# Four image loops written out, and a routed expert layer with another second layer, other gate transposes and another order

### What is the reference?

```python
def _L0_ffn_ref(features, router_w1, router_b1, router_w2, router_b2, expert_w1, ..., expert_b3):
    E, D, H, TOP_K = (6, 64, 64, 2)
    rh = jax.nn.relu(features @ router_w1 + router_b1)
    expert_logits = jax.nn.softmax(rh @ router_w2 + router_b2, axis=-1)
    top_w, top_i = jax.lax.top_k(expert_logits, TOP_K)
    routing_weights = jax.nn.softmax(top_w, axis=-1)
    h1 = jax.nn.relu(jnp.einsum('bsd,edh->bseh', features, expert_w1) + expert_b1)
    h2 = jax.nn.relu(jnp.einsum('bseh,ehf->bsef', h1, expert_w2) + expert_b2)
    expert_out = jnp.einsum('bsef,efo->bseo', h2, expert_w3) + expert_b3
    sel = jnp.take_along_axis(expert_out, top_i[:, :, :, None], axis=2)
    return jnp.sum(sel * routing_weights[..., None], axis=2)
...
h = _L0_tok_ref(x, L0_tok_W)
h = h + _L0_attn_ref(_layernorm(h, axis=-1), ...)
h = h + _L0_ffn_ref(_layernorm(h, axis=-1), ...)
h = h + _L1_attn_ref(_layernorm(h, axis=-1), ...)
h = h + _L1_ffn_ref(_layernorm(h, axis=-1), ...)
```

### What does the change do?

In the token, linear, routed and softmax stages the hardware loops over images become Python loops, so that the instructions of every image are written out. In the routed stage a second-layer block becomes one matmul with a 128-column block-diagonal weight in place of two with 64 columns side by side (the off-diagonal zeros are in the packed weights already). The gates' tile is widened from 38 to 128 columns and turned by a transpose in place of a matmul with the identity. First layers 0 and 1 and second layer 0 of the next image move from the head of the image into the tail of the image before, on TensorE and on ScalarE; for image 0 they stand ahead of the loop.

```diff
@@ -204,7 +204,7 @@
             @block.sync
             def _(sp):
                 sp.dma_start(rf[:, :], tok_w).then_inc(rf_in, 16)
-                with sp.Fori(0, B // U) as i:
+                for i in range(B // U):
                     for u in range(U):
                         b = i * U + u
 
...
@@ -389,7 +389,7 @@
 
 
             body(None, 0, 1)
-            with engine.Fori(0, B // R - 1) as i:
+            for i in range(B // R - 1):
                 for half in range(2):
                     q = i * R + U * half
                     body(q, q + U, half)
@@ -613,7 +613,7 @@
         rT = st.sb("rT", [33, S])
         route = st.sb("route", [P, 8, NT, E6])
         best = st.sb("best", [P, 8, NT])
-        gates = st.sb("gates", [P, NT, GR])
+        gates = st.sb("gates", [P, NT, P])
         gT = st.sb("gT", [GR, S], F32R)
         h1 = st.sb("h1", [P, 2, 512])
         h2 = st.sb("h2", [P, E6, 512])
@@ -636,7 +636,7 @@
 
         def each_image(engine, body):
 
-            with engine.Fori(0, B // U - 1) as i:
+            for i in range(B // U - 1):
                 for u in range(U):
                     body(i * U + u, u, True, True)
             body(B - 2, 0, True, False)
@@ -680,18 +680,14 @@
                     k, p = q * NB + j, blocks[j][1]
                     pe.wait_ge(h2_sb.sem, h2_sb.before(k, 2))
                     pe.wait_ge(h1_sb.sem, h1_sb.now(k))
-                    for e in range(2):
-                        last = nc.tensor.matmul(ps_2[64 * e:64 * e + 64, j % 2, :],
-                                                tw.wt("ew2", lo=P * p + 64 * e, n=64), h1[:, j % 2, :],
-                                                start=True, stop=True, tile_position=(0, 64 * e))
-                    last.then_inc(h2_mm.sem, 1)
+                    nc.tensor.matmul(ps_2[:, j % 2, :], tw.wt("ew2", lo=P * p, n=P), h1[:, j % 2, :],
+                                     start=True, stop=True).then_inc(h2_mm.sem, 1)
 
                 def gates_t(q):
 
                     pe.wait_ge(gate.sem, gate.now(q))
                     for t in range(NT):
-                        last = nc.tensor.matmul(ps_x[0:GR, P * t:P * t + P], gates[:, t, :], tw.ct("ident"),
-                                                start=True, stop=True)
+                        last = nc.tensor.transpose(ps_x[:, P * t:P * t + P], gates[:, t, :], tw.ct("ident"))
                     last.then_inc(gT_mm.sem, 1)
 
                 def spread(q, j):
@@ -723,9 +719,6 @@
                     last.then_inc(o_tr.sem, 1)
 
                 def body(q, u, front, norm):
-                    first_layer(q, u, 0)
-                    first_layer(q, u, 1)
-                    second_layer(q, 0)
                     first_layer(q, u, 2)
                     second_layer(q, 1)
                     gates_t(q)
@@ -744,11 +737,16 @@
                         router_hidden(q + 1, 1 - u)
                     second_layer(q, 5)
                     spread(q, 3)
+                    if front:
+                        first_layer(q + 1, 1 - u, 0)
                     spread(q, 4)
                     if front:
                         router_logits(q + 1)
+                        first_layer(q + 1, 1 - u, 1)
                     spread(q, 5)
                     third_layer(q)
+                    if front:
+                        second_layer(q + 1, 0)
                     outputs_t(q)
 
                 prime(pe, [x_mm, r_mm, l_mm, gT_mm, h1_mm, h2_mm, b_mm, o_mm, o_tr])
@@ -757,6 +755,9 @@
                 tokens_t(0, 0)
                 router_hidden(0, 0)
                 router_logits(0)
+                first_layer(0, 0, 0)
+                first_layer(0, 0, 1)
+                second_layer(0, 0)
                 each_image(pe, body)
 
             @block.scalar
@@ -803,9 +804,6 @@
                     nc.scalar.copy(o[:, :], ps_o[:, :]).then_inc(o_sb.sem, 1)
 
                 def body(q, u, front, norm):
-                    first_relu(q, 0)
-                    first_relu(q, 1)
-                    second_relu(q, 0)
                     first_relu(q, 2)
                     second_relu(q, 1)
                     gates_high(q)
@@ -821,9 +819,12 @@
                         router_hidden(q + 1)
                     second_relu(q, 5)
                     if front:
+                        first_relu(q + 1, 0)
+                        first_relu(q + 1, 1)
                         router_exp(q + 1)
                     outputs(q)
                     if front:
+                        second_relu(q + 1, 0)
                         best_exp(q + 1)
                     if norm:
                         ln.square(act, q + 2, u)
@@ -836,7 +837,10 @@
                 ln.square(act, 1, 1)
                 tokens_high(0, 0)
                 router_hidden(0)
+                first_relu(0, 0)
+                first_relu(0, 1)
                 router_exp(0)
+                second_relu(0, 0)
                 best_exp(0)
                 each_image(act, body)
 
@@ -982,7 +986,7 @@
         def each_image(engine, body):
 
             body(0, 0, 3, True)
-            with engine.Fori(0, (B - 4) // U) as i:
+            for i in range((B - 4) // U):
                 for u in range(U):
                     body(i * U + u + 1, (u + 1) % U, 3, False)
             for q in range(B - 3, B):
```

More of the change, by code:

```diff
@@ L250, in token_major @@
                     last.then_inc(tr_mm.sem, 1)
-                with pe.Fori(0, B // U) as i:
+                for i in range(B // U):
                     for u in range(U):
@@ L264, in _ @@
                 nc.scalar.copy(wt[:, :, :], ps_h[:, 0, 0, :].rearrange("p (o k) -> p k o", k=8)).then_inc(fold_sb, 1)
-                with act.Fori(0, B // U) as i:
+                for i in range(B // U):
                     for u in range(U):
@@ L275, in _ @@
                 prime(dve, [h_out])
-                with dve.Fori(0, B // U) as i:
+                for i in range(B // U):
                     for u in range(U):
```

### What did one profiled run look like?

One profiled execution on the slowest core, in us unless ns is written; L12 is line 12 of the kernel. 1 busy time (PEld: TensorE's weight loads), 2 busy tenths in 40 slices (PEclk: granted clock), 3 DMA queues, 4 the chain that ended last, 5 costly groups with the idle time before them and its releaser, 6 DMA issues.

```text
span 3968.2 us, 65994 instructions
## 1 busy us (share of the span) xinstructions
PE 3508.8 (88%) x25468; PEld 1892.0 (48%) x25468; DVE 2600.4 (66%) x4041; ACT 2000.5 (50%) x2844; POOL 1285.1 (32%) x1924
## 2 busy tenths in 40 slices
PE   8877788885999997599999999999999999999994
PEld 5367444433555554344444444444444444444442
DVE  0156355544555443588888888888888888888882
ACT  0033344441333332266666666666666666666662
POOL 0023211101111111224444544445444454444545
PEclk9955699995999997699999999999999999999996
DMA  6300000000000000222212221222221222222210
GB/s 246 136 0 0 1 0 0 0 0 0 1 0 0 0 0 8 41 41 42 42 34 41 44 44 35 38 44 41 44 39 35 42 44 41 39 39 41 42 31 6
DMA packets 64239, 131.28 MB, mean 33 GB/s; under 512 B 38233, under 2 KB 38361, under 8 KB 61913
## 3 DMA queue, kind: packets, MB, share of 16 engines
q1 hardware_dynamic: 63979, 127.73, 14.8%
HBM read 38.48 MB, written 4.19 MB: 11 GB/s over the span
## 4 chain that ended last, share of the span: by engine, by line
PE 37%; DVE 12%; ACT 6%; issue 4%; POOL 1%; SPq 0%; DMA 0%; POOLq 0%; DVEq 0%
PE exp_ps_o L1662 11%; PE exp_ring L1646 9%; DVE exp_neg_max L1956 7%; PE exp_ring L1623 6%; ACT exp_probs L1840 5%; PE exp_ps_m L1693 3%; PE exp_ring L1635 2%; PE exp_ps_m L1749 1%; PE exp_ps_m L1715 1%; PE exp_ps_m L1677 1%; DVE exp_oT L1981 1%; PE exp_ps_m L1710 1%; DVE exp_q_lo L1993 1%; ACT exp_fT L1875 1%; PE exp_ps_m L1725 1%
## 5 line engine op out<-in xcount | busy, mean ns | idle before, releaser
L1956 DVE TENSOR_REDUCE exp_neg_max<-exp_ring 128x2 f32<-128x1024 f32 (+3 forms) x1536 | 1448.8, 953 | 299.4 <-PE exp_ring L1635 194.5
L1840 ACT ACTIVATE exp_probs<-exp_ring 128x1024 f32<-128x1024 f32 (+3 forms) x1536 | 1226.2, 809 | 663.2 <-PE exp_ring L1646 654.6
L2193 POOL TENSOR_SCALAR_AFFINE_SELECT exp_probs<-exp_probs 128x256 f32<-128x256 f32 x1024 | 417.7, 409 | 1217.3 <-ACT exp_probs L1840 1212.3
L1646 PE MATMUL exp_ring<-exp_q,exp_k 64*128 64x512 f32 (+3 forms) x3072 | 717.7, 444 | 50.0 <-DVE exp_neg_max L1956 43.2
L1623 PE MATMUL exp_ring<-exp_k,exp_q 63*128 63x512 f32 (+3 forms) x3072 | 605.0, 379 | 98.8 <-ACT exp_probs L1840 74.1
L1662 PE MATMUL exp_ps_o<-exp_probs,exp_v 128*32 128x512 f32 (+3 forms) x6144 | 667.0, 506 | 3.8 <-POOL exp_probs L2193 3.0
L1646 PEld LDWEIGHTS exp_ring<-exp_q,exp_k 64*128 64x128 f32 x3072 | 305.9, 185 | 637.9 <-DVE exp_neg_max L1956 308.1
L1623 PEld LDWEIGHTS exp_ring<-exp_k,exp_q 63*128 63x128 f32 x3072 | 307.2, 189 | 201.7 <-ACT exp_probs L1840 126.2
L1635 PE MATMUL exp_ring<-exp_masks 64*128 64x128 bf16 x4096 | 309.1, 224 | 0.0
L1198 DVE TENSOR_REDUCE att_neg_max<-att_ps_s 128x1 f32<-128x1024 f32 x128 | 156.4, 1222 | 139.1 <-PE att_ps_s L1036 138.2
L1060 PE MATMUL att_ps_o<-att_probs,att_v 128*65 128x512 f32 x512 | 237.8, 592 | 0.0
(11 more groups left out here) (302 smaller groups left out, 5027.9 us busy)
## 6 DMA issues: line engine op xcount, KB each, us to landing
tok_x<-x SPq DMA_DIRECT2D x16, 2176.0 KB, 8.4
exp_q<-exp_q_hi SPq DMA_DIRECT2D x512, 64.0 KB, 2.4
exp_k<-exp_k_hi SPq DMA_DIRECT2D x128, 128.0 KB, 2.4
exp_q<-exp_q_lo SPq DMA_DIRECT2D x256, 64.0 KB, 2.3
exp_k<-exp_k_lo SPq DMA_DIRECT2D x128, 64.0 KB, 2.4
exp_live<-exp_sees SPq DMA_DIRECT2D x256, 32.0 KB, 2.0
exp_q<-exp_m_rows SPq DMA_DIRECT2D x256, 4.0 KB
out<-exp_o SPq DMA_DIRECT2D x16, 256.0 KB, 2.7
```

The source lines that it names most:

```text
L1646: last = nc.tensor.matmul(slot[:, e, 0:w], k_in[n][64 * e:64 * e + 64, P * kb:P * kb + P], q_in[n][j][64 * e:64 * e + 64, q0:q0 + w], star ...
L1840: nc.scalar.activation(probs[:, step % 3, 2 * j:2 * j + 2, 0:w], ring[(2 * p) % 3][:, :, 0:w], ACT.Exp, scale=float(DH) ** 0.5).then_inc(s ...
L1956: nc.vector.tensor_reduce(neg_max[:, c, 2 * j:2 * j + 2, qb], ring[(2 * p + 1) % 3][:, :, 0:w], axis=AX_X, op=ALU.max, negate=True).then_i ...
L2193: nc.gpsimd.affine_select(block, block, pattern=[[0, 2], [1, P]], base=0, channel_multiplier=-1, compare_op=ALU.is_ge, fill=zero).then_inc ...
```

### What were the times without the change?

| what | before |
|---|---|
| median of 3 runs | 3975.14 us (3973.4 to 3994.14) |
| profiled execution, its own time | 3969.85 us |
| span of the profile | 3968.2 us |
| TensorE matmul busy | 3508.8 us (88%) |
| VectorE / ScalarE / GpSimd busy | 2600.4 / 2000.5 / 1285.1 us |
| mean granted TensorE clock of the span | 0.918 |
| linear attention, 320 to 345 us: TensorE busy, granted clock | 19.63 of 25 us, 0.50 |
| routed layer, 820 to 845 us: TensorE busy, granted clock | 21.69 of 25 us, 1.00 |
| routed layer, 745 to 770 us: TensorE busy, granted clock | 22.32 of 25 us, 0.86 |
| softmax attention, 1020 to 1045 us: TensorE busy, granted clock | 24.77 of 25 us, 1.00 |

### What happened to the run time?

Run time went down by 1.0%.

The changed kernel takes 3933.93 us, the median of six runs (3923.34 to 3940.59), against 3975.23 us for the kernel before, also of six runs. The ratio is 0.9896 with a 95% interval of 0.9879 to 0.9913: faster by 41 us.

A forecast was written before the change was run, and what follows sets the result against it. TensorE was taken to bound the routed stage: 3.0 us saved an image, less a new 0.9 us wait, leaves 2.1 us, 32 us in all, plus 5 us for the clock. Predicted 3938 us, between 3912 and 3958 us.

The forecast's parts named there:

- Shorter work: Routed stage, TensorE: gates' transposes fall from 1.91 to 1.09 us, 0.8 us an image; second-layer blocks save 0.5 us an image.
- Filled waits: Routed stage, TensorE: waits of 0.69 and 1.02 us are filled with the next image's blocks, 1.7 us an image.
- What is given back: Routed stage: TensorE arrives some 2.5 us earlier, the routing chain starts a little later; a new gates wait near 0.9 us.
- The clock: Routed stage: a fuller TensorE should see the lower clock less often, 5 us added to the gain.
- The loops: Written-out loops bring next to nothing; in the softmax stage TensorE was already busy 24.77 of 25 us.
- The way to the slower side: Routed stage: second exponential late at lower clock, TensorE waits for gates; image 27.6 us, 3989 us; chance of slower 0.04.

### Why was the prediction right, and where its terms were off?

The forecast was 3938 us, 37 us less than before; 3934 us and 41 us were measured, in the range and in the direction. The main cause of the outcome lies in the routed layer, where an image went from 26.68 to 24.43 us: 15 x 2.25 = 34 us. Of this about 20 us (15 x 1.35) is a shorter image at the full TensorE clock, 25.28 to 23.93 us, and about 14 us that images at the lower clock all but vanished: the granted clock in the middle of the stage went from 0.92 to 1.00. The forecast had 32 and 5 us for the two: a sum that came out right, by luck, with two errors that offset each other.

- Shorter work. The forecast took 0.8 us an image off for the gates' transposes and 0.5 us for the six second-layer blocks. From the start of the gates' transposes to the next piece the profile has 1.84 us before and 0.85 us after, so 1.0 us. All pieces of TensorE together, without waits, went from 22.0 to 20.5 us, so 0.5 us are left for the second layer with the pieces around it. The two terms held: 1.5 us against 1.3. The Trainium skill, page "Perfetto Trace Analysis", section "Transposes", says to turn data by a transpose and not by a matmul; the trace agrees (1.91 us to 1.09 us).
- Filled waits. The waits of 0.69 us for the output copy and of 1.02 us for the first hidden block are gone from the profile as forecast. With the order alone changed, the kernel took 3951.7 us (ratio 0.9951, 0.9932 to 0.9971), and with the second layer and the gates' transposes alone changed 3956.2 us (0.9954, 0.9932 to 0.9975).
- What is given back. Here the forecast failed in size. It had one new wait of 0.9 us for the gates, and so 0.8 us less waiting an image. There are two: 1.36 us for the gates and 0.80 us for the next image's tokens, because the variance of their normalization stands behind the gates on VectorE, and two GpSimd pieces of 1.64 and 2.04 us behind that. The wait for the turned gates' rest grew as well, from 0.68 to 1.02 us; one ahead of a spread fell from 0.93 to 0.28 us. In all a full-clock image waited 3.3 us before and 3.5 us after. The chain was read up to the gates and not past them, and the terms were added as if they did not touch each other. With the order alone changed, a full-clock image took 24.4 us and waited 1.12 us for the gates, close to the forecast of this part; TensorE's shorter pieces then brought only 0.45 us more, while its waits grew from 2.1 to 3.5 us. So a full-clock image fell by 1.35 us and not by 2.1.
- The clock. The forecast gave it 5 us, as a by-product of a fuller TensorE; it was worth about 14 us. That reason fell too: in the middle of the stage TensorE was less busy than before (231.74 us of 270 for 241.83) at the higher clock, and images at the full clock alone show the same (20.5 of 23.93 us for 22.0 of 25.28). The new order alone had a clock of 0.94 and the shorter work alone 0.90; only both together had 1.00. Moving one VectorE piece of the changed kernel (the centering of the image after next, ahead of the last product), so that TensorE waits 0.68 us less for the gates, brought the low clock back (0.88) and cost 24 us; matmuls that nobody reads, added there to fill the waits, left it where it was (0.87) and cost another 19 us. The section "HAM oscillation — how this bites in real kernels" of the Trainium skill's page "TensorE: Matmul & The Clock Gate" puts swings of the clock down to long waits between bursts of matmuls; between the first two images and the last two no wait of TensorE is longer than 1.4 us in any of these kernels, so such waits are not what this trace shows.
- The loops. The image loops written out alone gave 3970.4 us, ratio 0.9995 (0.9975 to 1.0014): nothing, as forecast.
- The way to the slower side. The forecast feared that the second exponential of the routing, which stands on ScalarE behind a hidden block that follows the third layer, comes late at the lower clock. In the change's full-clock images it came in time, with no wait on VectorE ahead of the weights' sum. But the danger was there: in three low-clock images of the same kernel VectorE waited 0.53, 1.43 and 2.56 us for it, and with the centering moved it waited in every image, 0.86 us at the full clock and up to 2.7 us at the lower one. The change was spared because its images kept the full clock.

What stays open is why the change's images run at the full clock from 526 us until the last two, whose third layers take 4.49 us. Router logits computed over 128 columns in place of six took 11.6 us off the kernel with written-out loops and 18 us off the kernel with the moved VectorE piece; but low-clock images remained in both, and in the second the clock still fell inside the wide logits. What an image holds does not decide alone: with the loops written out and nothing else changed, images of the same work took 25.28, 26.35, 26.31 and 27.95 us in turn, three times over. When the images come in time may decide, and no run here varied that by itself. Nothing in the change was made for the clock, and one small move undid it.

The profiled pair of executions differs by 46.6 us, more than the medians; 8.4 us of that lie after the softmax stage's last tokens, in instructions that the change does not touch. That part took from 2498 to 2526 us in ten profiles of kernels that are all alike there, a spread of the size that single runs of one kernel show (17 us among the six of the change).

### What carries over to other kernels?

When waits of one engine are filled, follow the chain of the engine that takes over not to the first product but to the last one that the next round needs: here the gates were late by 1.36 us and the tokens, which hang behind them on VectorE and GpSimd, by another 0.80. Once that chain sets the pace, shorter work on the first engine comes back as waiting: 1.5 us of shorter TensorE work and two filled waits of 1.7 us together made an image at the full clock only 1.35 us shorter. In a stage where TensorE's granted clock moves, time one iteration at the full clock and one at the lower clock apart, and price a change by both; the mean hides which of the two moved. A reordering that shortens a chain can still lose more to the clock than it wins, as the moved centering did (24 us slower), so it has to be measured as a whole.

### What did the runs show of the hardware that was not expected?

The granted clock of almost identical instruction streams differs: 1.00 in the change, 0.88 after one VectorE piece (the centering) was moved, with TensorE's own order unchanged. In the change eleven images follow each other at 23.90 to 23.94 us and the clock falls in none; with the centering moved and the waits filled by added matmuls they follow at 27.23 to 27.29 us and it falls in each at its logits. From the third image on the clock fell at two places in the ten profiles: from the router's logits (sixteen matmuls of six columns in 1.84 us) to the third layer behind them, and at the tokens' transposes or just ahead of them, behind waits of 1.0 and 0.8 us. With the loops written out alone, the lower clock made an image of 25.28 us one of 26.35 or of 27.95 us.

The zeros of the block-diagonal weight cost nothing: a 128-wide second-layer block took 1.02 us where two 64-wide ones side by side took 1.08 us.
